# A bf16 tile is transposed by DMA instead of by TensorE and ScalarE

**Trace summary.** One profiled execution on the slowest core, in us unless ns is written; L12 is line 12 of the kernel. 1 busy time (PEld: TensorE's weight loads), 2 busy tenths in 40 slices (PEclk: granted clock), 3 DMA queues, 4 the chain that ended last, 5 costly groups with the idle time before them and its releaser, 6 DMA issues.

```text
span 538.0 us, 11703 instructions
## 1 busy us (share of the span) xinstructions
PE 508.7 (95%) x4062; PEld 379.8 (71%) x4062; DVE 467.9 (87%) x793; ACT 352.3 (65%) x857; POOL 390.9 (73%) x425
## 2 busy tenths in 40 slices
PE   6676899999999999999999999999999999999876
PEld 2555677777777777777777777777777777777542
DVE  2789999999899989999989998999998999989954
ACT  2673667677766766667776676666776667666562
POOL 3547575887777777788777787778877778776661
PEclk9798999999999999999999999999999999999999
DMA  7855335555544554555554555455555455443301
GB/s 251 313 145 152 79 91 133 152 148 148 145 126 142 146 145 124 147 148 143 151 142 125 148 139 151 125 147 144 147 152 138 126 151 138 119 118 86 92 29 50
DMA packets 104025, 73.92 MB, mean 137 GB/s; under 512 B 73632, under 2 KB 73632, under 8 KB 103968
## 3 DMA queue, kind: packets, MB, share of 16 engines
q1 hardware_dynamic: 103440, 73.05, 49.8%
q10 hardware_dynamic: 528, 0.13, 0.1%
HBM read 39.60 MB, written 16.78 MB: 105 GB/s over the span
## 4 chain that ended last, share of the span: by engine, by line
PE 81%; DVE 9%; issue 3%; ACT 3%; DMA 2%; POOL 1%; ACTq 0%; POOLq 0%; SPq 0%; DVEq 0%
PE bank L922 20%; PE bank L924 20%; PE bank L923 20%; PE bank L979 5%; PE bank L992 5%; PE bank L916 5%; PE bank L1022 5%; DMA wraw<-in_L_xattn_Wq 2%; DVE wraw L792 1%; DVE WTl_o L609 1%; DVE wblk L762 1%; DVE wraw L637 0%; POOL R L315 0%; DVE wraw L797 0%; DVE QA L657 0%
## 5 line engine op out<-in xcount | busy, mean ns | idle before, releaser
L337 POOL TENSOR_TENSOR R<-fs,R 128x512 f32<-128x512 f32 x31 | 40.4, 1304 | 82.0 <-ACT fs L502 82.0
L922 PE MATMUL bank<-WTh_k,cTh 128*128 128x512 f32 x128 | 54.5, 426 | 4.6 <-DVE WTl_k L609 4.6
L922 PE MATMUL bank<-WTh_v,cTh 128*128 128x512 f32 x128 | 56.1, 438 | 0.0
L481 ACT ACTIVATE cl<-bank 128x512 f32<-128x512 f32 x32 | 19.1, 597 | 56.1 <-DVE bank L743 56.1
L293 POOL TENSOR_TENSOR QA<-QA,bqA 128x512 f32<-128x512 f32 x32 | 54.1, 1690 | 1.7 <-DVE QA L657 1.7
L657 DVE STREAM_TRANSPOSE QA<-qN 128x512 f32<-128x512 f32 x32 | 34.7, 1084 | 21.6 <-ACT qN L439 21.5
L922 PE MATMUL bank<-WTh_o,oTh 128*128 128x512 f32 x128 | 50.8, 396 | 2.3 <-DVE oTl L688 2.3
L923 PE MATMUL bank<-WTl_k,cTh 128*128 128x512 f32 x128 | 51.5, 403 | 0.0
L924 PE MATMUL bank<-WTh_k,cTl 128*128 128x512 f32 x128 | 51.4, 401 | 0.0
L750 DVE SCALAR_TENSOR_TENSOR xdq<-cl,blk 128x512 bf16<-128x512 f32 x32 | 49.9, 1559 | 1.3 <-ACT cl L483 1.3
L922 PE MATMUL bank<-WTh_q,xTh 128*128 128x512 f32 x128 | 50.8, 397 | 0.0
(11 more groups left out here) (139 smaller groups left out, 1437.6 us busy)
## 6 DMA issues: line engine op xcount, KB each, us to landing
R<-in_x SPq DMA_DIRECT2D x32, 256.0 KB, 4.2
cin<-in_ctx SPq DMA_DIRECT2D x32, 256.0 KB, 3.0
xin<-in_x_T SPq DMA_DIRECT2D x32, 256.0 KB, 3.0
KBD<-KA SPq DMA_DIRECT2D x128, 64.0 KB, 2.0
v_scratch<-vN SPq DMA_DIRECT2D x32, 256.0 KB, 2.0
VV<-v_scratch SPq DMA_DIRECT2D x32, 256.0 KB, 3.4
out<-R SPq DMA_DIRECT2D x32, 256.0 KB, 4.9
PBD<-PT SPq DMA_DIRECT2D x126, 64.0 KB, 2.0
```

The source lines that it names most:

```text
L337: pool.tensor_tensor(R[:, t % RING, :], fs[:, :], R[:, t % RING, :], ALU.add).then_inc(out_ok, 1)
L922: pe.matmul(bank[:, :], h_, WTh[i][:, k, :], start=(k == 0), stop=False)
```

**Old kernel.**

| what | value |
|---|---|
| median of 3 runs | 539.81 us |
| the profiled execution, its time | 539.9 us |
| the profiled execution, its span | 538.0 us |
| granted TensorE clock, mean of the span | 0.989 |
| busy share of the span: PE, DVE, POOL, ACT | 95%, 87%, 73%, 65% |
| chain of work that ended last: PE, DVE, ACT, DMA | 81%, 9%, 3%, 2% |
| one step in the steady part (from one `xdq` transpose to the next, 306.57 to 321.54 us) | 14.97 us |
| the ACT copy to `xdT` (line 496) | 32 times, median 577 ns |
| DMA engines busy in the steady slices | about half of the time |
| spread of P or of K: one DMA, 64 KB, from issue to landing | 2.0 us (median) |
| four such issues on SP | 2.4 us |
| the load of transposed x on SP (line 160): start, duration | 304.28 us, 0.46 us |

**Task.**

```python
x = x + tanh(g_xattn) * xattn(layernorm(x), ctx, ctx, Wq, bq, Wk, bk, Wv, bv, Wo, bo)
# xattn: per token, scores between the 16 heads of that token (head size 32),
#        softmax over them, weighted sum of V, then the output projection Wo
x = x + tanh(g_ffn) * ffn(layernorm(x), weight, bias, x_tensor_scale)
# ffn:  xq, xs = quantise(x)     # blocks of 16 features: one e4m3 scale, e2m1 values
#       xdq = xq * xs            # dequantised
#       out = (xdq @ wdq.T) * output_scale + bias
```

**Patch.** The PE transposes and the ACT copy go. SP issues four transposing DMAs from `xdq` to `xdT` at the end of its step, after the loads of context and x. DVE's next `xdq` and the feed-forward wait for those DMAs; the feed-forward takes over the wait for its bank from the transposes.

```diff
-        b_dT = b_dF[:, 0:D // 2].bitcast(BF16)
...
+            def turn_xdq(t):
+                sp.wait_ge(xdq_ok, t + 1)
+                if valid(t - 1):
+                    sp.wait_ge(F_mm, t)
+                for k in range(KC):
+                    sp.dma_start(xdT[:, P * k:P * k + P], xdq[:, P * k:P * k + P], transpose=True).then_inc(xdT_in, 16)
...
                 if valid(i + 4):
                     load_c(i + 4)
                     load_x(i + 4)
+                if valid(i - 2):
+                    turn_xdq(i - 2)
...
-            def dequantised_T(t):
-                act.wait_ge(dT_mm, t + 1)
-                if valid(t - 1):
-                    act.wait_ge(F_mm, t)
-                act.activation(xdT[:, :], b_dT, ACT.Copy).then_inc(xdT_ok, 1)
...
-                if valid(i - 3):
-                    dequantised_T(i - 3)
...
             def dequantise(t):
                 dve.wait_ge(cl_ok, t + 1)
                 if valid(t - 1):
-                    dve.wait_ge(dT_mm, t)
+                    dve.wait_ge(xdT_in, 64 * t)
...
-            def transpose_xdq(t):
-                pe.wait_ge(xdq_ok, t + 1)
+            def feed_forward(t):
+                pe.wait_ge(xdT_in, 64 * (t + 1))
                 if valid(t - 1):
                     pe.wait_ge(fs_ok, t)
                 else:
                     pe.wait_ge(wf_ok, 2)
-                transposes(b_dT, xdq, ident16, dT_mm)
-
-            def feed_forward(t):
-                pe.wait_ge(xdT_ok, t + 1)
...
-                if valid(i - 2):
-                    transpose_xdq(i - 2)
```

More of the change, by code:

```diff
@@ L100, in build @@
         v_out, v_in = [sem(f"v_out{i}") for i in range(2)], [sem(f"v_in{i}") for i in range(2)]
+        xdT_in = sem("xdT_in")
         kbd_in, pbd_in = sem("kbd_in"), sem("pbd_in")
```

**Outcome.** The kernel now needs 8.1% more time.

The changed kernel takes 584.0 us (median of 4 runs, 582.22 to 585.43) against 539.89 us before (539.22 to 540.14). The ratio is 1.0815, with a 95% interval of 1.0791 to 1.0839: it is 8.15% slower. The profiled execution has a span of 582.0 us, 44.0 us more than before, at a mean granted TensorE clock of 0.977 against 0.989.

The account below looks back on a forecast made before the run. The prediction took TensorE's queue to bound the steady part. From 539.8 us it took 5.6 us for the transposes over 31 steps and added 3.3 us at the end: 537.5 us, range 532 to 575.

Parts of the forecast that it names:

- The ACT copy is off the path: Steady part: only what leaves TensorE's queue counts, so dropping the ScalarE copy was given no gain of its own.
- Removing the PE transposes: Steady step: transposes hold PE 0.32 us, but scores also need POOL's Q bias, so 0.18 us a step returns.
- I estimate 0.6 to 0.9 us for a transposing one, which fits: SP's queue, steady step: issue time guessed for each of four transposing DMAs, against room of 0.95 to 1.25 us each.
- The room on SP: SP's time from xdq to the P spread: 3.8 us of 8.2 us left for four issues, 0.95 us each.
- the slack of the K spread: Before the scores: about 1.2 us to spare, taken to raise SP's room per issue from 0.95 to 1.25 us.
- The end of the kernel: Last xdq to feed-forward: nothing hides DMA latency, so 1.09 us becomes 4.4 us and 3.3 us are given back.
- The way to a slower kernel: SP's queue: at 1.5 us an issue, P and K spreads come late, 1.0 us a step, 574 us; slower overall 0.44.

**Why the prediction was wrong.**

The main cause of the measured outcome: the SyncE queue issues nearly all DMAs of the loop in program order, and the four transposing issues cost it 5.3 us a step in the mean (5.8 us in the step looked at). That makes its own step 16.4 us, where the step was 14.97 us before, so the spreads of K and P reach TensorE late. With plain copies of the same bytes in the same place the kernel took 538.2 us in place of 584.0 us. With the transposing DMAs kept but issued inside SP's 1.69 us wait for the V round trip it took 548.4 us. With no transposing DMA at all, but 8.1 us of tiny DMA issues a step, it took 659.8 us.

- **The ACT copy is off the path: right.** It was gone in every kernel with the new DMAs, and the kernel with plain copies gained only what the TensorE queue explains.
- **Removing the PE transposes is worth less than their 0.32 us a step, since the scores then wait for POOL's Q bias: right.** The prediction gave 0.18 us a step with 0.1 us for the semaphore. With plain copies the scores start 0.15 us after the bias, and the step falls from 14.97 to 14.83 us, 0.14 us. From the first scores to the last that gave 3.8 us, not 5.6 us. In the changed kernel itself none of it shows, as SyncE bounds the step there.
- **"I estimate 0.6 to 0.9 us for a transposing one, which fits": this is the step that failed.** A transposing issue took 1.23 us in the median of 128 and 1.30 us in the mean, and 4.92 us for four at the end of the kernel, where the DMA engines were busy 12% of the time (570 to 577 us). So the high price doesn't come from other traffic. A plain issue of the same 128x128 tile took 0.60 us in the median. In the steady step looked at, one of the four took 2.07 us, which made 5.80 us together. The prediction set its estimate beside plain issues of "0.33 to 0.6 us", but the kernel before also has one of 1.18 us (median), the store, so an issue of over 1 us was there to be seen.
- **The room on SP was put too high.** The prediction counted 0.95 us an issue plus 0.3 us from the slack of the K spread. In the trace before, the V round trip, the store and the load take 4.0 us, not 4.3 us, and the K slack was 1.85 us, not 1.2 us. What failed here is that the slack counts as room in every step. It can be spent once, not in each step: once SP is the longest loop, its step is its own sum. Without the transposing DMAs that sum is 10.65 us, so against 14.97 us the room was (14.97 - 10.65) / 4 = 1.08 us an issue. The median of 1.23 us is above that; the estimate of up to 0.9 us was below it.
- **The end of the kernel: right in kind, mis-sized.** The way from `xdq` to the feed-forward was forecast 3.3 us longer and was 5.6 us longer, again for the issue time: 4.92 us for the four instead of 2.4 us. With plain copies it was 2.6 us longer.
- **The way to a slower kernel was named, with too small a price.** For 1.5 us an issue the prediction had 1.0 us a step and 574 us. In the step looked at, with 1.45 us an issue, it was 10.65 + 5.80 = 16.45 us, 1.5 us more than before; the mean growth was 1.4 us. The 31 steps from the first V fetch to the last cost 41.3 us. The time of 584.0 us lies above the range, whose upper bound of 575 us was built on that price.
- **A term that the sum did not have: the long issues.** With the four at their usual price SyncE's step is 15.59 us, 0.6 us more than before. The other 0.8 us of the growth goes with one issue in nearly every step that took 0.4 to 1.2 us more than usual. With plain copies and with the tiny DMAs such issues came too; before the change there were none in the steady part. Their cause stays open.

Two sentences of the Trainium skill bear on this. Advanced Engine Details and Errata, X-Bar Transpose (TRN2), says that transposing DMAs are as fast as regular ones; the traces differ: from issue to landing it was 2.4 us against 1.9 us for the plain copy of the same tile, and the issue 1.23 us against 0.60 us. DMA: Bandwidth & Descriptors, Issuing engines are not separate DMA queues, calls the time that a sequencer takes to initiate a DMA "usually small relative to the DMA itself"; here it was half of the time to landing, and as the issues are serial while the landings overlap, their sum set the step.

**What to carry to other kernels.**

Before work is moved to DMAs, add up one step of the queue that issues them: every issue, plus the waits that sit inside the loop. If the sum with the new issues comes near the step of the engine that bounds the kernel, the other transfers of that queue can come late rather than the new one: here the spreads of K and P did, and the feed-forward never waited in the steady part. Take the sum from whole steps, not from medians: four issues at the median are 4.9 us here, and in the mean they took 5.3 us. Count issues and their kind, not bytes: here 512 bytes cost SP about as much as 64 KB, and a transposing issue twice a plain one. When an in-order queue waits for its own transfer to land, independent issues belong in that wait; moving four of them there took the penalty from 44.1 to 8.6 us.

**What was not expected of the hardware.**

- A transposing DMA of a 128x128 bf16 tile holds the issuing queue for 1.23 us (median, least 1.10), a plain one of the same tile for 0.60 us, one of 512 bytes on a single partition for 0.59 us.
- In the variants with 18 or 26 issues a step on SyncE's queue, most steady steps have one issue that takes 0.4 to 1.6 us more than its median, and it isn't always the same one: in the changed kernel it was a transposing issue in the step shown above (2.07 us for a usual 1.23), in other steps the load of context (1.40 us for 0.58) or of transposed x (1.25 us for 0.46). The kernel before, with 14 issues a step, has none from 98 us on. No run here isolates the cause.
